# First attention stage: the softmax sums come from columns of ones beside V, the mask opens the score accumulation, and the engines' orders are rearranged

### Which function is being tuned?

```python
# x: 32 x 256 x 128, 16 heads of 8
h = layernorm(x)
q, k, v = split(h @ W_qkv.T)              # heads: 16 x 256 x 8
q, k = rope(q), rope(k)
scores = q @ k.T / sqrt(8)
scores = where(causal, scores, -inf)
o = softmax(scores) @ v
x = x + merge_heads(o) @ W_out.T
...
x = x + ffn(layernorm(x))                 # two layers of windowed attention and MLP
```

### What does the change do?

In the padded 32 columns of V, the first 8 or the next 8 hold a head's values (by whether its group of four is even or odd), and 8 of the last 16 hold ones, so that one product gives the weighted values and the sums. Two groups of four heads accumulate into the same half bank. A VectorE shuffle copies the sums to the partitions of the values; the inversion, the multiplication and the output projection then run twice per sequence where they ran four times. The mask's matmul is now the first of each pair's accumulation and the row-max scores are added to it; the pair is released after the scores' last matmul. The slots of most other operations move, and the second layer norm is applied one period later, for which one more period is run at the end.

```diff
-        w_out = sb("w_out", [128, CHUNKS, 128])
+        w_out = sb("w_out", [128, 2, 128])
...
-        ones = sb("ones", [128, 32])
...
+        den = sb("den", [128, T])
-        oT = sb("oT", [128, CHUNKS, T])
+        oT = sb("oT", [128, 2, T])
...
+        def v_half(i, b):
+
+            return v[i][:].rearrange("p t (e b j) w -> p (t e) b j w", e=2, b=2)[:, :, b]
...
-            for p in range(SEQS - 2, SEQS + 2):
+            for p in range(SEQS - 2, SEQS + 3):
                 period(p, p % 2)
...
+            for i in range(2):
+                nc.gpsimd.memset(v[i][:, :, :, 0:16], 0.0).then_inc(const_set, 1)
+                for b in range(2):
+                    for cols, value in ((slice(16, 24), 1.0 - b), (slice(24, 32), float(b))):
+                        nc.gpsimd.memset(v_half(i, b)[:, :, :, cols], value).then_inc(const_set, 1)
...
+                    if k == 7:
+                        add_rotated(p)
+                    if k == 9:
+                        low_part(p)
+                    if k == 13 and live(p - 3):
+                        pool.wait_ge(rstd2_set, count(p - 3, 1))
+                        norm_apply(p - 3, z[:, rows(p - 3), :], mean_var2, rstd2, z_centred, z_set)
+                    if k == 15 and live(p + 2):
...
-                    nc.tensor.matmul(bank_s[i][:, 0:128], q[:, 0:128], k[:, 0:128], start=True, stop=False, skip_group_check=True)
+                    nc.tensor.matmul(bank_s[i][:, 0:128], q[:, 0:128], k[:, 0:128], start=False, stop=False, skip_group_check=True)
...
-                    last = nc.tensor.matmul(bank_s[i][:, 128:384], q[:, 128:256], k[:, 0:256], start=False, stop=False,
+                    last = nc.tensor.matmul(bank_s[i][:, 128:384], q[:, 128:256], k[:, 0:256], start=False, stop=True,
                                             skip_group_check=True)
-                return last
+                last.then_inc(s_mm, 1)
...
                     score_wait(p, k)
+                    mask_scores()
                     score_first(k, par)
...
-                if live(p):
-                    mask_scores()
...
-                    last = nc.tensor.matmul(diag, identb[:], mask_q[:], start=False, stop=True, skip_group_check=True)
-                last.then_inc(s_mm, 1)
+                    nc.tensor.matmul(diag, identb[:], mask_q[:], start=True, stop=False, skip_group_check=True)
...
-                for half in range(2):
-                    for kt in range(2):
-                        for j in range(4):
-                            h = 4 * c + j
-                            lhs = v[par][:, kt, h, :] if half == 0 else ones[:]
-                            dst = bank_o[32 * j:32 * j + 32, half * T + kt * 128:half * T + 256]
-                            src = probs[:, h % 8, 0:256] if kt == 0 else probs[:, h % 8, 256:384]
-                            last = nc.tensor.matmul(dst, lhs, src, start=(kt == 0), stop=(kt == 1), skip_group_check=True)
+                for kt in range(2):
+                    for j in range(4):
+                        h = 4 * c + j
+                        src = probs[:, h % 8, 0:256] if kt == 0 else probs[:, h % 8, 256:384]
+                        last = nc.tensor.matmul(bank_o[32 * j:32 * j + 32, kt * 128:256], v[par][:, kt, h, :], src,
+                                                start=(c % 2 == 0 and kt == 0), stop=(c % 2 == 1 and kt == 1), skip_group_check=True)
...
-                for c in range(CHUNKS):
-                    last = nc.tensor.matmul(bank_m[:, i * 128:(i + 1) * 128], oT[:, c, i * 128:(i + 1) * 128],
-                                            w_out[:, c, :], start=(c == 0), stop=(c == CHUNKS - 1))
+                for e in range(2):
+                    last = nc.tensor.matmul(bank_m[:, i * 128:(i + 1) * 128], oT[:, e, i * 128:(i + 1) * 128],
+                                            w_out[:, e, :], start=(e == 0), stop=(e == 1))
...
                     if k == 2 and live(p - 1):
                         transpose_max(p - 1)
-                    if k in (4, 7) and live(p - 1):
-                        place_max(p - 1, k // 7, 1 - par)
-                    if k in (11, 12) and live(p - 2):
-                        project_out(p - 2, k - 11)
+                    if live(p):
+                        if k in (0, 2, 8):
+                            spread(p, {0: 1, 2: 2, 8: 3}[k])
+                        if k == 11:
+                            project_v(p, par)
+                    if live(p - 1):
+                        if k in (3, 9):
+                            place_max(p - 1, k // 9, 1 - par)
+                        if k == 13:
+                            weigh(p - 1, 0, 1 - par)
+                    if live(p - 2):
+                        if k in (0, 6, 10):
+                            weigh(p - 2, {0: 1, 6: 2, 10: 3}[k], par)
+                        if k in (14, 15):
+                            project_out(p - 2, k - 14)
                     if live(p + 1):
-                        if k == 1:
+                        if k == 2:
                             transpose_x(p + 1)
-                        if k == 5:
+                        if k == 4:
                             project_qk(p + 1, 1 - par)
-                        if k == 6:
+                        if k == 7:
                             project_swapped(p + 1, 1 - par)
-                    if k == 14 and live(p):
-                        project_v(p, par)
+                        if k == 12:
+                            spread(p + 1, 0)
...
+            def align_den(s, e):
+
+                dve.wait_ge(o_mm, count(s, 4, 2 * e + 1))
+                if e == 1 or live(s - 1):
+                    dve.wait_ge(logd_set, count(s, 2, e - 1))
+                dve.sem_inc(dve_held, 1)
+                nc.vector.stream_shuffle(den[:], bank_o[:, 0:T], [16 + i % 16 for i in range(32)]).then_inc(den_set, 1)
...
-                nc.vector.tensor_tensor(oT[:, c, :], bank_o[:, 0:T], inv_den[:], ALU.mult).then_inc(oT_set, 1)
+                nc.vector.tensor_tensor(oT[:, e, :], bank_o[:, 0:T], inv_den[:], ALU.mult).then_inc(oT_set, 1)
 
             def period(p, par):
                 for k in range(16):
-                    if k == 3 and live(p - 1):
-                        set_max(p - 1, 1 - par)
-                    if k in (5, 8) and live(p - 1):
-                        add_max(p - 1, k // 8, 1 - par)
+                    if k == 12 and live(p - 2):
+                        normalize(p - 2, 1)
                     if k % 2 == 0 and live(p):
                         row_max(p, k, par)
...
+                    if live(p - 1):
+                        if k == 0:
+                            cut_max(p - 1, 1 - par)
+                        if k == 2:
+                            set_max(p - 1, 1 - par)
+                    if live(p - 2):
+                        if k in (1, 11):
+                            align_den(p - 2, k // 11)
+                        if k == 3:
+                            normalize(p - 2, 0)
...
+                    if k in (3, 9) and live(p - 1):
+                        add_max(p - 1, k // 9, 1 - par)
+                    if k == 5 and live(p - 3):
...
-                nc.scalar.activation(log_den[:], bank_o[:, T:2 * T], ACT.Ln).then_inc(logd_set, 1)
...
+                nc.scalar.activation(log_den[:], den[:], ACT.Ln).then_inc(logd_set, 1)
...
-                        nc.scalar.activation(v[par][:, :, :, 0:DA],
-                                             bank_7[:, 0:T].rearrange("p (t h d) -> p t h d", t=2, d=DA),
-                                             ACT.Copy).then_inc(v_set, 1)
+                        for b in range(2):
+                            nc.scalar.activation(v_half(par, b)[:, :, :, DA * b:DA * b + DA],
+                                                 bank_7[:, 0:T].rearrange("p (te b j d) -> p te b j d", b=2, j=4, d=DA)[:, :, b],
+                                                 ACT.Copy).then_inc(v_set, 1)
...
-    wo = np.zeros((128, CHUNKS, 128), f)
+    wo = np.zeros((128, 2, 128), f)
     for h in range(HA):
-        wo[32 * (h % 4):32 * (h % 4) + DA, h // 4, :] = woT[DA * h:DA * h + DA, :]
+        r = 32 * (h % 4) + DA * (h // 4 % 2)
+        wo[r:r + DA, h // 8, :] = woT[DA * h:DA * h + DA, :]
```

More of the change, by code:

```diff
@@ L211, in attention_stage @@
         o_mm = sem("o_mm")
+        den_set = sem("den_set")
         logd_set = sem("logd_set")
@@ L263, in _ @@
         def _(pool):
-            nc.gpsimd.memset(v[0][:], 0.0).then_inc(const_set, 1)
-            nc.gpsimd.memset(v[1][:], 0.0).then_inc(const_set, 1)
-            nc.gpsimd.memset(ones[:], 1.0).then_inc(const_set, 1)
+            for i in range(2):
[3 more added lines that the diff above has]
+                        nc.gpsimd.memset(v_half(i, b)[:, :, :, cols], value).then_inc(const_set, 1)
             nc.gpsimd.memset(eps[:], EPS).then_inc(const_set, 1)
@@ L317, in period @@
```

(109 more changed lines are left out.)

### Where does the old version spend its time?

The page is one execution under the profiler, slowest core; times in us unless marked ns, Lnnn a source line. Parts: engine busy times, 40 slices in busy tenths (PEclk is TensorE's granted clock), DMA queues, the critical chain, the costliest instruction groups (busy, mean ns, idle before and its releaser), DMA issues. The chain is left out here.

```text
span 2433.1 us, 84182 instructions
## 1 busy us (share of the span) xinstructions
PE 2180.5 (90%) x30976; PEld 1691.9 (70%) x30976; DVE 1611.2 (66%) x3793; ACT 1249.8 (51%) x2545; POOL 941.7 (39%) x1544
## 2 busy tenths in 40 slices
PE   5899999999984799999999987958999999999699
PEld 3566666666653577777777777946777777777599
DVE  3667676776662577777777756836777777777376
ACT  1666666666663344444444436834444444444386
POOL 1444454445442433333333313533333333333055
PEclk8999999999997799999999998969999999999899
DMA  3000000000001111111111101111111111111011
GB/s 108 2 1 0 0 0 0 0 0 0 0 1 31 27 29 27 26 26 26 26 26 26 26 19 33 36 42 28 28 26 26 26 26 26 26 26 27 24 31 39
DMA packets 68756, 54.51 MB, mean 22 GB/s; under 512 B 7685, under 2 KB 66865, under 8 KB 68529
## 3 DMA queue, kind: packets, MB, share of 16 engines
q1 hardware_dynamic: 68656, 53.17, 8.9%
HBM read 10.67 MB, written 8.39 MB: 8 GB/s over the span
## 5 line engine op out<-in xcount | busy, mean ns | idle before, releaser
L767 POOL TENSOR_TENSOR b_unit<-b_rot_c,b_rot_s 128x256 f32<-128x256 f32 x512 | 387.4, 777 | 810.5 <-DVE b_rot_s L1048 509.4
L553 DVE TENSOR_REDUCE a_row_max<-quad 128x2 f32<-128x256 f32 (+1 forms) x512 | 261.2, 552 | 143.2 <-PE quad L444 143.1
L1047 DVE TENSOR_TENSOR b_rot_c<-bank,b_tab_c 128x512 f32<-128x512 f32 x256 | 176.6, 690 | 224.3 <-ACT b_sq_all L1157 217.0
L274 POOL TENSOR_SCALAR_AFFINE_SELECT a_probs<-a_probs 128x256 f32<-128x256 f32 x512 | 198.7, 406 | 325.9 <-ACT a_probs L647 325.9
L1157 ACT ACTIVATE b_sq_all<-bank 128x512 f32<-128x512 f32 x256 | 152.4, 595 | 264.6 <-PE bank L818 264.6
L1011 DVE TENSOR_REDUCE b_row_max<-quad 128x4 f32<-128x512 f32 (+1 forms) x256 | 198.9, 819 | 106.1 <-PE quad L867 106.1
L647 ACT ACTIVATE a_probs<-quad 128x768 f32<-128x768 f32 x256 | 206.5, 807 | 105.9 <-PE quad L420 101.7
L1138 ACT ACTIVATE b_probs<-quad 128x1280 f32<-128x1280 f32 x128 | 158.7, 1240 | 178.0 <-PE quad L897 178.0
L816 PE MATMUL bank<-b_hT_hi,b_w_qk_hi 128*128 128x256 f32 x512 | 174.7, 341 | 34.4 <-DVE b_rot_s L1048 25.6
L1048 DVE TENSOR_TENSOR b_rot_s<-bank,b_tab_s 128x512 f32<-128x512 f32 x256 | 174.3, 681 | 0.0
L1064 DVE TENSOR_TENSOR b_heads<-b_unit,b_rep 128x512 f32<-128x512 f32 x256 | 164.3, 684 | 2.0 <-DMA b_rep<-b_rn 2.0
(11 more groups left out here) (174 smaller groups left out, 5942.9 us busy)
## 6 DMA issues: line engine op xcount, KB each, us to landing
b_rep<-b_rn SPq DMA_DIRECT2D x256, 128.0 KB, 2.6
out<-c_res SPq DMA_DIRECT2D x64, 128.0 KB, 1.8
xa<-L_attn_x_dram SPq DMA_DIRECT2D x32, 128.0 KB, 2.1
a_sel_raw<-a_sel_dram SPq DMA_DIRECT2D x1, 1024.0 KB, 7.4
b_sq_all<-b_w_qk_dram SPq DMA_DIRECT2D x2, 512.0 KB, 3.9
c_w<-c_w_dram SPq DMA_DIRECT2D x2, 342.0 KB, 3.1
b_rope<-b_rope_dram SPq DMA_DIRECT2D x1, 512.0 KB, 3.5
b_sq_all<-b_w_v_dram SPq DMA_DIRECT2D x2, 256.0 KB, 4.2
```

Source lines behind the costliest of these rows:

```text
L274: nc.gpsimd.affine_select(out=diag, in_=diag, pattern=[[0, 2], [1, 128]], compare_op=ALU.is_ge, fill=0.0, base=0, channel_multiplier=-1).t ...
L553: nc.vector.tensor_reduce(row_maxs[par][:, i, h:h + 2], pair_s[:, :, cols], AX.X, ALU.max).then_inc(max_set, 1)
L767: nc.gpsimd.tensor_tensor(g["unit"][u][:, half, :], g["rot_c"][u % 2][:, half, :], g["rot_s"][u % 2][:, 1 - half, :], ALU.add).then_inc(s_ ...
L1047: nc.vector.tensor_tensor(g["rot_c"][u % 2][:], src, g["tab_c"][:, u % 2], ALU.mult).then_inc(s_["rot"], 1)
```

### How fast was the old version?

| | before |
|---|---|
| median of three runs | 2430.18 us |
| profiled execution's own time | 2434.72 us |
| its span in the profile | 2433.1 us |
| TensorE (PE) busy | 2180.5 us, 90% |
| VectorE (DVE) busy | 1611.2 us, 66% |
| ScalarE (ACT) busy | 1249.8 us, 51% |
| GpSimd (POOL) busy | 941.7 us, 39% |
| granted TensorE clock, mean | 0.962 |

### What did the forecast say?

TensorE bounds the first stage; of 3.9 us removed per sequence, 2.9 us arrive after waits (about 19 us each), 93 us over 32 sequences, less some 2 us for the extra period: 2340 us, range 2312 to 2382 us.

### What happened to the run time?

Run time went down by 2.2%.

The kernel after takes 2381.19 us (median of four runs, 2374.18 to 2383.43 us), beside 2431.36 us for the kernel before on the same chip. The ratio is 0.9784, with a 95% interval of 0.9771 to 0.9798: faster by 50 us.

A forecast was written before the change was run, and what follows sets the result against it.

The forecast's parts named there:

- What bounds the stage: First stage, steady stretch: TensorE bounds the kernel, busy 20.0 of 21.9 us per sequence.
- The size of the removed work: TensorE, per sequence: products with ones lose 2.8 us, half the output projection 1.1 us, 3.9 us in all.
- the waits for row maxima: TensorE between pairs in the first stage: waits of 1.1 us per sequence before will grow, so not all 3.9 us arrive.
- VectorE: First stage: stays near 15.2 us per sequence; two multiplications of 0.42 us go, two shuffles estimated at the same size come.
- The mask: Each pair's accumulation: putting the mask first adds no matmul and hardly shortens the loop from scores to row maxima.
- The step that failed: the clock: First stage, steady stretch: TensorE read at full granted clock before; no term for a lower clock after.
- The strongest way to be slower: Weighting-to-multiplication chain before a row maximum: engines wait in turn; at 4.5 us per sequence, about 2450 us; chance of slower 0.06.

### Why was the prediction right in direction, and too large?

The main cause of the measured 50 us is the TensorE work that left a stage bound by TensorE: with the products and the projection's second half put back into the new kernel, it took 2420.4 us and 21.33 us per sequence, where the changed kernel's undisturbed sequences, those at full clock, take 19.03 us. Some 33 us more were given back to the granted clock: every second sequence of the changed kernel has a stretch of some 7 us at 0.51 of the full clock and takes 21.93 us, and a kernel that kept the clock up took 2348.4 us.

The forecast was 2340 us, with a range of 2312 to 2382 us. That the measured 2381.2 us lies 0.8 us inside the range is luck: two of its four runs lie above it (2383.3 and 2383.4 us), and nothing in the forecast stood for the clock.

- **What bounds the stage: right.** The prediction said that TensorE sets the pace before, with 20.0 of 21.9 us per sequence. Putting its removed work back into the new kernel cost 2.30 us per sequence, and 39 us in all (2420.4 beside 2381.2 us) although the clock came back to 1.00 with it.
- **The size of the removed work: right in the net, wrong in its parts.** The prediction took 0.7 us per weighting and 1.1 us for the projection, 3.9 us in all. It let the waits for row maxima grow by about 1 us and came to 19 us per sequence, 2.9 us less. At full clock the sequence takes 19.03 us, against 22.0 us before: 2.97 us. But TensorE is busy 17.0 us in it and not 16.1 us, so 3.1 us of busy time went per sequence and not 3.9 us. Its waits did not grow as a whole (1.9 us before, 2.0 us after): those at the first matmul of a pair, mostly for row maxima, fell from 1.2 to 0.4 us, and 1.4 us of new waits came at the start of the sequence. The two errors cancel in the sum. Of the 2.97 us, the removed work is worth 2.30 us, and 0.67 us comes from the new order, the mask's place and the halved chain of inverse and multiplication together, which the sum had counted as nothing. With the ones alone left out of the old kernel a sequence took 20.46 us, 1.55 us less instead of the predicted 2.8 us: TensorE's busy time fell by 2.1 us and its waits grew by 0.6 us.
- **VectorE: right.** The shuffle, which copies the sums to the partitions of the values, was estimated at the 0.42 us of a multiplication; it takes 0.447 us, and VectorE is busy 15.45 us per sequence, where 15.2 us were forecast.
- **The mask: right, nearly.** The prediction said that putting it first in each pair's accumulation hardly shortens the loop from scores to row maxima. With the mask moved back to the end, the kernel took 2384.0 us, and undisturbed sequences 19.3 us in place of 19.03 us.
- **The step that failed: the clock.** The sum read the full granted clock of the steady stretch before and carried it over without a word. The stretch went from 1.00 to 0.91: a sequence at 19.03 us and one at 21.93 us alternate, a mean of 20.48 us, so the clock takes back 1.45 us of the 2.97 us per sequence. With TensorE's waits at the start of each sequence filled by extra products, the clock stayed at 1.00, all sequences took 19.2 us, and the kernel 2348.4 us, 33 us less than the changed kernel and close to the predicted 2340 us, though TensorE did more. The loop of two sequences and its waits on other engines were left as they were there. That rules out the loop of two sequences, or a new chain of waits, as the reason for the alternation.
- **The strongest way to be slower didn't come.** The prediction feared that the chain of weighting, shuffle, logarithm, exponential and multiplication holds up the row maxima. The chain lets VectorE wait 24.1 us in 500 us before the multiplications, and it doesn't lengthen the undisturbed sequence beyond the forecast.

Why the clock fell in every second sequence only stays open. These are the starts of a sequence in which it fell and of the next, in which it stayed (busy time of PE, PEld, DVE, ACT and POOL, then the clock), and the two longest waits of TensorE in the first:

```profile
377.90:382.40 4.50, 3.40 (x42) 1.87 (x34) 3.99 (x13) 2.76 (x9) 1.71 (x5) 0.98 0.00 0
...
399.80:404.30 4.50, 3.42 (x42) 1.90 (x34) 4.02 (x13) 2.68 (x8) 1.64 (x5) 1.00 0.00 0
```

```profile
379.60 0.27 PE L487 MATMUL bank<-identb,a_parts 128*48 128x128 bf16 x2 [0.60 <-DVE a_parts L576]
...
381.15 0.39 PE L459 MATMUL bank<-a_neg_maxT,a_max_rows 48*128 48x256 bf16 x2 [0.40 <-DVE a_neg_maxT L582]
```

TensorE was busy 3.40 of the 4.5 us before the fall, with waits of 0.6 and 0.4 us, and the next start looks the same. So these waits matter, as filling them showed, but they don't tell the two kinds of sequence apart. The wait of 0.6 us alone doesn't lower the clock: the old kernel without the products with ones has one like it in each sequence, and kept its full clock. The mean busy time doesn't tell either: that kernel was busy 421.29 of 480 us, and the changed one, busy 434.16 of 480 us with its slowed matmuls, lost its clock.

The Trainium skill's page "TensorE: Matmul & The Clock Gate", in Part 1, says that the array's clock is gated to one of two rates, 1.2 and 2.4 GHz, by how busy the array has recently been. The trace agrees, with 0.51 and 1.00 granted and the same four matmuls at 2.07 and 1.13 us. The same page of the Trainium skill, in its section "A second HAM failure mode: psum-queue depth-cycling", tells of a kernel in which frequent short idling between groups of matmuls made the clock go back and forth between the two. The alternation of 19.03 and 21.93 us, with no wait of TensorE over 0.6 us in front of the fall shown above, agrees with that. What about the waits brought the clock down in this kernel is not shown.

### What carries over to other kernels?

When work is taken off TensorE and the engine then has to wait for others, read the granted clock of the stretch as a term of the sum: half of the 2.97 us per sequence that the change was worth at full clock went there, and the page's clock row showed it before any other view. Where TensorE's waits can't be taken away, repeating a product whose result doesn't change, in a wait that is there anyway, can be cheaper than the lower clock: 0.15 us per sequence were paid here and 1.45 us came back. Work taken off the engine that sets the pace was worth less than the time reckoned for it from the trace, in the old order (1.55 of 2.8 us per sequence) as in the new one (2.30 of 3.9 us): its busy time fell by less, and its waits grew by 0.6 and 0.9 us. The new order itself paid by leaving TensorE fewer waits at the same work, 1.1 us per sequence in place of 1.9 us.

### What did the hardware show that had not been expected?

The lower clock came and went in a fixed rhythm with the kernel: 19.03 and 21.93 us in turn, over the whole steady stretch, with no wait of TensorE longer than 0.6 us. Also, TensorE was busy for 17.0 us in an undisturbed sequence and for 20.06 us in the other with the same work, so a higher busy time here was a sign of a slower clock and not of more work done.
